# Nine matmuls on zeros around the first three groups of stack rows

## The edit

Before the first direct group TensorE now runs `keep_warm` four times, before the third once, and after the third four times. The bank that these matmuls write to becomes 5 in place of 7, for the six at the start too; bank 7 is one of the two that the direct groups use.

```diff
-    WARM, WARM_BANK = 6, 7
+    WARM, WARM_BANK = 6, 5
+    WARM_DIRECT, WARM_ITEMS = (4, 0, 1), 4
...
         for n in range(self.FIRST_DIRECT):
+            for _ in range(self.WARM_DIRECT[n]):
+                self.keep_warm(pe)
             self.direct(pe, n)
+        for _ in range(self.WARM_ITEMS):
+            self.keep_warm(pe)
 
     def keep_warm(self, pe):
         m = self.m
         pe.matmul(m.psum[:, self.WARM_BANK, :], m.warm[:, 0:P], m.warm, start=True, stop=True)
```

## What the kernel has to compute

```python
B, S, D, H = 4, 1024, 256, 16          # float32
def layernorm(x):
    return (x - mean(x)) / sqrt(var(x) + 1e-5)
x = L0_attn_x
y = layernorm(x)
q = (y @ Wq).reshape(n, s, H, DH)
k = (y @ Wk).reshape(n, s, H, DH)
v = (y @ Wv).reshape(n, s, H, DH)
attn = softmax(einsum('nqhd,nkhd->nqkh', q, k) / sqrt(DH), axis=-2)
z = einsum('nqkh,nkhd->nqhd', attn, v).reshape(n, s, d) @ Wout
x = x + layernorm(y + z)
...
```

## The kernel as it stood

| what | value |
|---|---|
| time, median of 3 runs | 490.58 us (487.64 to 491.18) |
| the profiled execution's own time | 488.7 us |
| its span on the slowest core, core 2 | 486.9 us (cores: 481.3 to 486.9) |
| mean granted TensorE clock by core | 0.933 to 0.945 |
| TensorE matmuls busy | 426.7 us, 88% |
| VectorE busy | 333.8 us, 69% |
| ScalarE busy | 269.6 us, 55% |
| share of TensorE in the chain that ended last | 61%, line 575 alone 3% |

### One profiled run, no edit

One profiled execution on the slowest core, in us unless ns is written; L12 is line 12 of the kernel. 1 busy time (PEld: TensorE's weight loads), 2 busy tenths in 40 slices (PEclk: granted clock), 3 DMA queues, 4 the chain that ended last, 5 costly groups with the idle time before them and its releaser, 6 DMA issues.

```text
span 486.9 us, 6203 instructions; the slowest of 8 cores (481.3 to 486.9 us)
## 1 busy us (share of the span) xinstructions
PE 426.7 (88%) x2248; PEld 215.6 (44%) x2248; DVE 333.8 (69%) x533; ACT 269.6 (55%) x521; POOL 86.5 (18%) x159
## 2 busy tenths in 40 slices
PE   7698859799999999989978998999899999999982
PEld 3464623233333333333436776774366533333331
DVE  5578638698988888880115777774688688995443
ACT  2542337577777777779943243035310478777850
POOL 6233200000314040400123234134000000101111
PEclk9899969899999999999958899899999889999996
DMA  6116437593010110300020000000000000000000
GB/s 176 24 39 133 124 75 170 103 158 80 3 45 6 43 30 19 103 11 5 0 78 0 0 2 1 1 0 1 1 0 5 0 3 3 5 1 5 11 21 13
DMA packets 17023, 18.28 MB, mean 38 GB/s; under 512 B 6022, under 2 KB 12704, under 8 KB 16992
## 3 DMA queue, kind: packets, MB, share of 16 engines
q1 hardware_dynamic: 16768, 17.81, 15.6%
q10 hardware_dynamic: 224, 0.07, 0.1%
HBM read 12.48 MB, written 5.24 MB: 36 GB/s over the span
## 4 chain that ended last, share of the span: by engine, by line
PE 61%; DVE 12%; ACT 12%; DMA 7%; issue 4%; POOL 2%; SPq 2%; ACTq 0%; POOLq 0%; DVEq 0%
PE psum L907 17%; PE psum L931 16%; ACT scratch L865 8%; DVE minus_max L825 5%; PE psum L887 4%; PE psum L575 3%; PE psum L1206 3%; PE psum L1208 2%; PE psum L1207 2%; PE psum L661 2%; PE psum L1188 2%; DMA max_parts<-max_parts 2%; PE psum L898 1%; DMA x_res<-in_x 1%; DMA q_stack<-q_rows 1%
## 5 line engine op out<-in xcount | busy, mean ns | idle before, releaser
L825 DVE TENSOR_REDUCE minus_max<-psum 128x1 f32<-128x1024 f32 x192 | 225.8, 1219 | 47.6 <-PE psum L887 47.0
L865 ACT ACTIVATE scratch<-psum 128x512 f32<-128x512 f32 x384 | 199.4, 608 | 72.4 <-PE psum L931 72.0
L931 PE MATMUL psum<-q_stack,k_stack 50*128 50x512 f32 x256 | 93.1, 464 | 19.7 <-ACT scratch L865 9.5
L907 PE MATMUL psum<-scratch,v_blocks 128*32 128x512 f32 x768 | 106.4, 627 | 3.1 <-ACT scratch L865 1.4
L887 PE MATMUL psum<-k_stack,q_stack 48*128 48x512 f32 x256 | 94.1, 472 | 5.2 <-DVE k_stack L107 3.8
L931 PEld LDWEIGHTS psum<-q_stack,k_stack 50*128 50x128 f32 x256 | 42.2, 191 | 92.6 <-ACT scratch L865 67.4
L931 PE MATMUL psum<-k_stack 50*128 50x512 f32 x128 | 43.9, 462 | 4.4 <-ACT scratch L865 3.3
L887 PEld LDWEIGHTS psum<-k_stack,q_stack 48*128 48x128 f32 x256 | 40.8, 191 | 11.4 <-DVE minus_max L825 5.1
L887 PE MATMUL psum<-k_stack 48*128 48x512 f32 x128 | 44.2, 464 | 1.6 <-DVE k_stack L1584 1.1
L1413 DVE SCALAR_TENSOR_TENSOR scratch<-psum,v_blocks,scratch 128x256 f32<-128x256 f32 x64 | 27.1, 477 | 17.0 <-issue 9.8
L813 POOL TENSOR_TENSOR max_parts<-turned,zeros 128x32 fp32r<-128x32 f32 x12 | 3.0, 252 | 195.0 <-DVE turned L830 195.0
(11 more groups left out here) (169 smaller groups left out, 453.1 us busy)
## 6 DMA issues: line engine op xcount, KB each, us to landing
q_stack<-q_rows SPq DMA_DIRECT2D x14, 192.0 KB, 7.4
k_stack<-k_rows SPq DMA_DIRECT2D x18, 128.0 KB, 5.0
q_rows<-staging SPq DMA_DIRECT2D x9, 256.0 KB
expert_raw<-in_expert_w SPq DMA_DIRECT2D x8, 256.0 KB, 2.9
x_res<-in_x SPq DMA_DIRECT2D x4, 256.0 KB, 5.5
k_rows<-staging SPq DMA_DIRECT2D x4, 256.0 KB
scratch<-in_wq SPq DMA_DIRECT2D x1, 896.0 KB, 4.4
k_rows<-staging SPq DMA_DIRECT2D x4, 128.0 KB
```

The lines of the kernel that those rows point to most:

```text
L825: dve.tensor_reduce(m.minus_max[:, par, unit:unit + 1], m.psum[:, bank:bank + 2, :], AX.XY, ALU.max, negate=True).then_inc(self.item_done, 1)
L865: act.activation(self.probs[s % self.P_SLOTS][:, h, :], m.psum[:, self.st_bank(r, i)[0], :], ACT.Exp, scale=SCALE).then_inc(self.exp_done, 1)
L907: ins = pe.matmul(m.psum[h * VW:(h + 1) * VW, self.PV_BANK, :], self.values(r, s, h), self.probs[s % self.P_SLOTS][:, h, :], start=(s == 0 ...
L931: pe.matmul(m.psum[:, bank, :], self.keys(rows, r, h // 2, slice(s * P, (s + 1) * P)), self.queries(rows, r, h // 2, slice(0, HQ)), start= ...
```

## Timing with the edit

Run time went up by 1.2%.

The changed kernel took 495.19 us (median of 8 runs, 492.76 to 518.06) beside 489.44 us for the kernel before, now also of 8 runs. The ratio is 1.0123, with a 95% interval of 1.0091 to 1.0156: 6.0 us slower. Highest values such as 518.06 us come from runs in which one die was clocked lower; ratios here leave such runs out. The profiled execution took 494.72 us, with a span of 492.9 us on core 2, the slowest before as well.

A forecast was written before the change was run, and what follows sets the result against it. Bound at 14 to 23 us by waits between TensorE and the two engines emptying its banks; zeros cost 8.5 us, pauses hide 3.5 us, the clock returns 1.4 us: 3.6 us later, 494.0 us, likely 490.0 to 497.5.

The forecast's parts named there:

- the sum for the first scores: Before the first scores: nine zeros cost 8.5 us, pauses hide 3.5 us, the clock gives back 1.4 us: 3.6 us later.
- The price of one matmul on zeros: On TensorE, one full-width float32 matmul on zeros takes 0.94 us, from 32 records of 15.1 us.
- The four ahead of the first group: Before the first direct group, four zero matmuls take 3.8 us in TensorE's 1.93 us pause for split rows of x.
- The clock's return of 1.4 us on the three groups: In the three direct groups, 18 matmuls at full clock take 4.56 us in place of 5.99 us.
- The one ahead of the third group: One zero matmul before the third direct group finds hardly a pause: the second group lasts about as long as emptying the first.
- the last four in a pause of 1.56 us: After the third direct group, four zero matmuls take 3.8 us in TensorE's 1.56 us pause for the last stack rows.
- That the end moves by just that amount: From first scores to end: pieces follow each other on the chain of waits, so the 3.6 us delay reaches the end.
- The way to the other side: Zeros bring low-clock cores up earlier from 13 us and through later pauses, making good the delay by the end: about 489 us.

## Review

### Why the forecast held, and which of its steps did not

The main cause of the loss is the length of the zeros on TensorE's queue ahead of the first scores. The same nine matmuls at 128 columns in place of 512 let the first scores begin at 22.2 us in place of 27.85 us, 5.65 us earlier, and the kernel took 489.67 us, 1.0007 times the kernel before, in place of 495.19 us, 1.0123 times: 1.16%, or 5.7 us. The two kernels have the same instructions in the same places, so this pair tells the price of the length by itself. Against the kernel before, 3.8 us of the measured 6.0 us are there when the first scores begin (24.05 to 27.85 us, median of the cores).

The measured 495.19 us lie inside the forecast range of 490.0 to 497.5 us, but the larger chance, 0.70, went to a change within 1%; the measured 1.23% is on the side that had 0.26. Two things helped the number. The base of 490.58 us, of three runs, came down to 489.44 us with eight: from there a step of 3.6 us would have ended at 493.0 us. And within the sum for the first scores, forecast as 3.6 us and measured as 3.8 us, three terms were each off and made up for one another; that is luck.

- **The price of one matmul on zeros, said to be 0.94 us: right.** Four took 3.60 us at the full clock, 0.90 us each. A page of the Trainium skill, "FP8 and Floating Point Precision", section "TensorE Precision Notes", says that true float32 takes four passes through the array. The trace comes near it: six matmuls of the same products as the direct groups, in reduced float32, took 1.52 us at the full clock in the kernel before, 0.25 us each, and the zeros 3.6 times that.
- **The four ahead of the first group, said to cost 3.8 us in a pause of 1.93 us, so 1.9 us: too small.** They moved the first group by 2.8 us (16.15 to 18.95 us, median). The pause was read on the one profiled core; on five of eight cores it was 1.08 to 1.18 us. And the zeros met the lower clock on six cores, where they took 4.4 to 5.6 us in place of 3.6 us; on these the clock was back at 15.5 to 19.2 us, while they ran.
- **The clock's return of 1.4 us on the three groups: right in kind, but too large.** On every core the granted clock was 1.00 for all three. With only the four zeros ahead, the time from the start of the groups to the first scores fell from 7.9 to 6.9 us, 1.0 us. Part of what the matmuls won went into a wait: the third group stood 0.41 to 0.43 us for its bank on every core.
- **The one ahead of the third group, said to find hardly a pause, and the last four in a pause of 1.56 us, together 3.2 us: too large.** All nine zeros made the same stretch 8.9 us in place of 6.9 us with the four ahead only, so these five cost 2.0 us: the one 0.2 us, as it ran mostly in the wait for the bank, and the last four 1.8 us. The terms together, 2.8 - 1.0 + 2.0 us, give the 3.8 us seen at the first scores.
- **That the end moves by just that amount: wrong.** The time rose by 6.0 us, so some 2.2 us are lost behind the first scores (1.1 us on the median core of the profiles, whose span went from 484.15 to 489.05 us). They do not come from the zeros' length: with the narrow zeros the first scores were 1.85 us earlier than in the kernel before, and the time was the same. In both kernels with nine zeros the sixth and seventh store of the maxima take 2.1 to 2.9 us in place of 1.5 us (median of the cores), TensorE waits 0.6 to 1.5 us for the sixth at about 178 to 188 us on five of eight cores, and the first attention is 1.2 and 0.9 us longer than in the kernel before. The handover to the experts takes 15.65 us in both, 13.75 us in the kernel before, but the experts' matmuls behind it win most of that back: together 81.0 us before and 81.55 and 81.45 us in these two. In the changed kernel the clock was at 0.50 to 0.60 from 250 to 260 us on five cores, and at 1.00 on the other three, whose handover took 12.0 to 12.1 us. What sets that clock is open, and no run took one of these differences away alone.
- **The way to the other side, cores brought up earlier and the delay made good later: half of it happened.** The clock was up in all three groups, but nothing was made good. Three cores that later found their clock early, after the long pause at about 65 to 70 us, ran into a wait of 1.7 to 2.5 us for maxima and a second fall of the clock, and took 177.9 to 180.7 us for the first attention, where the kernel before mostly takes 176.3 us.

What stays open: the four zeros ahead alone delay the first scores by only 0.45 us, and yet cost 1.15% (493.98 us); the five behind alone delay them by 2.6 us and cost 1.07% (493.87 us). Their slow stores of the maxima lie at other places than with nine zeros, and four cores with the four ahead, six with the five behind, waited 2.3 to 3.0 us for the maxima of the second half of queries. With stores and loads of query rows moved behind the maxima this wait was gone, but the four ahead still cost 1.08% (494.17 us): the mean core came down from 4.6 to 1.9 us above the kernel before, the slowest only from 5.7 to 5.4 us. And four more zeros behind the direct groups brought the first scores 2.25 us later than the change and the time some 1.0 us up, with intervals that overlap. So the halves of the change do not add up to the whole, and only the price of the length at an equal number of instructions is settled.

### What to carry to other kernels

Measure filler work against the pause of every core, at the lower clock, before it is put ahead of the critical path: what was longer than the pause was paid to the end here, 5.7 us between nine zeros of 512 and of 128 columns, while both brought the direct groups to the same speed. The filler that fits cost no delay, but it did not win time either (1.0007). When a delay at the start is forecast to move the end by its own amount, look for transfers whose round trip has little slack: here a store of 32 KB, read back before each half, stood behind waits of up to 3.0 us when the program ahead of it was shifted by a few microseconds, and of up to 7.0 us when six stores were moved next to it. And a kernel with another number of instructions is no clean comparison here, as its slow stores lay elsewhere; the two with nine zeros had theirs at the same places.

### What the runs showed of the hardware

- A clock that comes back sooner can lengthen a stage. In the kernel before, the changed one and its two halves, 14 cores had their full clock back by 81 us, needed their maxima while query rows still filled the DMA (at about 200 GB/s where it was looked at), and waited 1.7 to 3.0 us; the store of 32 KB took 4.85 us on one of them where 1.5 us is usual, and the clock fell to 0.50 behind the wait. The 18 other cores, back at 82 to 89 us, had no such wait. With the query rows moved behind the maxima, three cores whose clock was back by 80 us did not wait and kept it.
- A load of code goes with a longer small transfer. With 0.02 MB of code on the way the store's issue and the read-back's lay 3.2 us apart in place of 1.5 us, and TensorE waited 1.46 us. Of 440 such trips in eleven profiles, the 126 with a load under way behind the store took 1.9 to 3.5 us, all but two of the others at most 1.52 us. No run moved the code alone, so the cause is read from this coincidence. The Trainium skill, "Runtime: NRT & Kernel Launch", section "Instruction fetch mechanics", calls the cost of going from one block of code to the next mostly hidden. For the engine's own stream no run here speaks against that; for a transfer on the critical path these traces, if the reading is right, do.
- How soon the clock comes back after a pause differs between cores that run the same program: after the pause that ends at 66 to 71 us in the kernel before, one core had it at 0.93 by 74 to 80 us, the others were at 0.50 there.
